# Mixer and mixture of experts: routing weights of the first two groups widened in float32 and transposed, their bfloat16 parts made a pass later

## The edit

For the first two units and the first two groups, `w_ps` is no longer made from `route`: VectorE (group 0) and ScalarE (group 1) write each float32 weight 32 times side by side (`wide`), and TensorE transposes that. The three parts of these units and the table `spread` are made in the second pass. The same is done at the start of the second half for the last unit. Beside this, the second unit's addition comes before the first step, the low part of the gate weights moves to GpSimd, some of ScalarE's splits of expert weights come in another order, the third unit's transpositions one step earlier, and the dummy matmuls number 14 and 5 where they were 12 and 3.

```diff
             def widen(u):                                   # ScalarE
+                act.wait_ge(mask_ready, u.n + 1)
+                for t in range(u.tiles):
+                    last = nc.scalar.activation(wide[u.slot][1][:, t], chosen[:, u.tile + t, EG:2 * EG, None].to_broadcast([P, EG, QI]), ACT.Copy)
+                last.then_inc(widened, 1)
...
-            for part in range(2):
+            for part in range(3):
                 split_high(0, part, 0)
-            spread_experts()
-            split_high(0, 2, 0)
             decay_factors(1, factors[1])
+            split_high(1, 0, 1)
             norm_h(first)
             invert(second)
             take_h(first)
-            split_high(1, 0, 1)
-            route_exps(first_routed)
             for part in range(1, 3):
                 split_high(1, part, 1)
+            route_exps(first_routed)
...
-            turn(0, 0, PASSES, {(0, 0): [lambda: take_route(first_routed)],
-                                (0, 2): [lambda: norm_h(second)],
+            turn(0, 0, PASSES, {(0, 2): [lambda: norm_h(second), lambda: widen(first_routed)],
                                 (0, 3): [lambda: take_h(second), lambda: norm_x(third)],
                                 (0, 4): [lambda: route_exps(second_routed), lambda: exps(third), lambda: fetch_silu(0)],
-                                (0, 5): [lambda: take_route(second_routed)]}, split=(2,))
+                                (1, 0): [lambda: widen(second_routed)],
+                                (1, 1): [spread_experts],
+                                (1, 2): [lambda: take_route(first_routed)],
+                                (1, 4): [lambda: take_route(second_routed)]}, split=(2,))
...
+                def turn_wide(t, w):                        # TensorE
+                    return nc.tensor.transpose(w_ps[:, t * P:(t + 1) * P], w.rearrange("p e i -> p (e i)"), ident[:])
+                if p is not None:
+                    pe.wait_ge(widened if slot else wide_ready, p + 1)
+                    for t in range(NT):
+                        last = turn_wide(t, wide[p][slot][:, t])
+                    last.then_inc(w_turned, 1)
+                    return
...
             turn_mixed(first)
-            keep_clock(12)
+            keep_clock(14)
             turn_h(first)
-            keep_clock(3)
+            keep_clock(5)
             logits(first_routed)
...
-            turn_parts(first_routed)
...
-            turn(0, 0, PASSES, {(0, 3): [lambda: logits(second_routed)],
-                                (0, 4): [lambda: turn_kv(third)],
-                                (0, 5): [lambda: turn_parts(second_routed)],
+            turn(0, 0, PASSES, {(0, 3): [lambda: logits(second_routed), lambda: turn_kv(third)],
                                 (1, 0): [first_counts],
+                                (1, 1): [lambda: turn_parts(first_routed)],
+                                (1, 3): [lambda: turn_parts(second_routed)],
                                 (1, 5): [lambda: turn_mixed(third)]},
...
+                    for t in range(u.tiles):                # VectorE, end of choose
+                        of_group = [a[u.slot][:, t, 0:EG, None].to_broadcast([P, EG, QI]) for a in (wts, mask)]
+                        last = nc.vector.scalar_tensor_tensor(out=wide[u.slot][0][:, t], in0=of_group[0],
+                                                              scalar=top_sum[u.slot][:, 1, t:t + 1], in1=of_group[1],
+                                                              op0=ALU.mult, op1=ALU.mult)
+                    last.then_inc(wide_ready, 1)
...
             choose(first_routed)
-            weigh(first_routed)
+            add_mixed(second)
...
-            turn(0, 0, PASSES, {(0, 0): [(add_mixed, second)],
+            turn(0, 0, PASSES, {(0, 0): [(stats_h, second), (keep_chosen, first_routed)],
                                 (0, 1): [(stats_x, third)],
                                 (0, 2): [(h_low, second)],
                                 (0, 3): [(largest, second_routed)],
-                                (0, 4): [(choose, second_routed), (weigh, second_routed)],
+                                (0, 4): [(choose, second_routed), (keep_chosen, second_routed)],
+                                (0, 5): [(weigh, first_routed)],
                                 (1, 0): [(count_first, None), (all_sums, third)],
+                                (1, 1): [(weigh, second_routed)],
```

More of the change, by code:

```diff
@@ L127, in program @@
         route = sb("route", [3 * E, T], BF16)
+        chosen = sb("chosen", [P, HT, E])
+        first_rest = sb("first_rest", [P, NT, E])
+        wide = [[sb(f"wide{i}_{g}", [P, NT, EG, QI]) for g in range(2)] for i in range(2)]
         counts = sb("counts", [P, E])
@@ L181, in program @@
         h_ps = [bank[0], bank[7], bank[7]]
-        logits_ps = [bank[4][:, 0:NT * E], bank[1][:, 0:NT * E], bank[7][:, 256:256 + E]]
+        logits_ps = [bank[1][:, 0:NT * E], bank[1][:, 0:NT * E], bank[7][:, 256:256 + E]]
         first_counts_ps = bank[7][:, 0:E]
         ranks_ps = bank[7][:, 288:288 + 2 * E]
-        parts_ps = [*(bank[i][:, 256:256 + NT * P // 2].bitcast(BF16) for i in (4, 1)),
+        parts_ps = [*(bank[7][:, 256:256 + NT * P // 2].bitcast(BF16) for _ in range(2)),
                     bank[7][:, 384:384 + P // 2].bitcast(BF16)]
@@ L197, in program @@
         wts = [ps.rearrange("p (n e) -> p n e", e=E) for ps in logits_ps]
-        rest = [ps.rearrange("p (n e) -> p n e", e=E) for ps in
-                (bank[4][:, 128:128 + NT * E], bank[1][:, 128:128 + NT * E], bank[7][:, 448:448 + E])]
+        rest = [first_rest, first_rest, bank[7][:, 448:448 + E].rearrange("p (n e) -> p n e", e=E)]
         replaced = [ps.rearrange("p (n e) -> p n e", e=E) for ps in
-                    (bank[4][:, 64:64 + NT * E], bank[1][:, 64:64 + NT * E], bank[7][:, 480:480 + E])]
+                    (bank[1][:, 64:64 + NT * E], bank[1][:, 64:64 + NT * E], bank[7][:, 480:480 + E])]
         def y_tile(t):
@@ L224, in program @@
         mask_ready, ranks_ready, parts_ready, parts_turned, route_ready = sem("mask_ready"), sem("ranks_ready"), sem("parts_ready"), sem("parts_turned"), sem("route_ready")
+        last_weighed, wide_ready, widened = sem("last_weighed"), sem("wide_ready"), sem("widened")
         h_hi_kept, h_lo_kept, counted = sem("h_hi_kept"), sem("h_lo_kept"), sem("counted")
@@ L404, in _ @@
                 power(u, u.first_norm)
+            pool.wait_ge(gate_hi_ready, 1)
+            pool.tensor_tensor(gate_lo[:], gate_sb[:], gate_hi[:].bitcast(F32), ALU.subtract).then_inc(gate_ready, 1)
             split_low(0, 0, 0)
@@ L435, in _ @@
             turn(0, 0, PASSES, {(0, 0): [lambda: power(second, second.second_norm)],
-                                (0, 2): [lambda: power(third, third.first_norm)]}, split=(2,))
+                                (0, 1): [lambda: power(third, third.first_norm)]}, split=(2,))
             def tiles_beside(it, k):
@@ L547, in take_route, with widen @@
                 nc.scalar.activation(route[:, bass.ds(u.tile * P, cols)], fr, ACT.Copy).then_inc(route_ready, 1)
+            def widen(u):
+                act.wait_ge(mask_ready, u.n + 1)
+                for t in range(u.tiles):
+                    last = nc.scalar.activation(wide[u.slot][1][:, t], chosen[:, u.tile + t, EG:2 * EG, None].to_broadcast([P, EG, QI]), ACT.Copy)
+                last.then_inc(widened, 1)
             def fetch_silu(n):
@@ L629, in _ @@
                 turn(0, it, WHOLE, tiles=tiles_beside, split=(1, 2) if it < TURNS - 1 else (1,))
-            turn(1, 0, WHOLE, {(0, 0): [lambda: take_route(later_routed(LATER[-1]))]}, split=(2,))
+            turn(1, 0, WHOLE, {(0, 2): [lambda: take_route(later_routed(LATER[-1]))]}, split=(2,))
             with act.Fori(1, TURNS - 1) as it:
@@ L684, in logits @@
             def logits(u):
+                if u.slot == 1:
+                    pe.wait_ge(mask_ready, 1)
                 if u is first_routed:
@@ L718, in turn_parts @@
                 pe.wait_ge(parts_ready, u.n + 1)
+                if u.slot < 2:
+                    pe.wait_ge(counted, 1)
+                    pe.wait_ge(route_ready, u.n)
                 to = parts_ps[u.slot]
@@ L742, in project, with weights @@
                 last.then_inc(ready, 1)
-            def weights(n, half, p, group):
+            def weights(n, half, p, slot, group, fresh=False):
                 pe.wait_ge(t1_ready, n + 1)
-                nc.tensor.matmul(w_ps[:, columns(p)], spread[:].rearrange("p e i -> p (e i)")[:, bass.ds(group * P, P)],
-                                 route[:, tokens_of(half, p)], start=True, stop=True).then_inc(w_turned, 1)
+                def turn_wide(t, w):
[6 more added lines that the diff above has]
+                    return
+                pe.wait_ge(tables_ready, 1)
+                pe.wait_ge(route_ready, NT + (HT - fresh if half else 0))
```

(54 more changed lines are left out.)

## What the kernel has to compute

```python
x = x + wkv(w, u, layernorm(x), ctx)         # 16 x 64 x 256: a decayed running mean over 64 positions
h = layernorm(x).reshape(1024, 256)
probs = softmax(h @ gate_w)                  # 32 experts
w, sel = top_k(probs, 8); w = w / w.sum()
# every expert takes its first C = 512 tokens, in token order
y_e = (silu(xg @ w_gate[e]) * (xg @ w_up[e])) @ w_down[e]     # 256 -> 96 -> 256
x = x + sum over chosen e of w * y_e
```

## Baseline

| what | before |
|---|---|
| median of 3 runs (range) | 258.68 us (258.53 to 258.70) |
| the profiled execution | 258.54 us, its span 256.8 us |
| granted TensorE clock, mean | 0.98 |
| TensorE busy | 239.4 us, 93% |
| VectorE busy | 136.3 us, 53% |
| ScalarE busy | 131.7 us, 51% |
| GpSimd busy | 151.2 us, 59% |

### One profiled run, no edit

One profiled execution on the slowest core, in us unless ns is written; L12 is line 12 of the kernel. 1 busy time (PEld: TensorE's weight loads), 2 busy tenths in 40 slices (PEclk: granted clock), 3 DMA queues, 4 the chain that ended last, 5 costly groups with the idle time before them and its releaser, 6 DMA issues.

```text
span 256.8 us, 4299 instructions
## 1 busy us (share of the span) xinstructions
PE 239.4 (93%) x1406; PEld 200.7 (78%) x1406; DVE 136.3 (53%) x349; ACT 131.7 (51%) x242; POOL 151.2 (59%) x140
## 2 busy tenths in 40 slices
PE   5657799899999999999999999999999999999993
PEld 2423689798798887888888778888888888888883
DVE  4598676574749836972886544242424242424243
ACT  1886656535595469358654722253535353434410
POOL 5127742339768694879476232385868586868630
PEclk9858999999999999999999999999999999999999
DMA  6941561000511505060504100001414141600002
GB/s 195 279 130 36 161 177 40 16 0 5 138 46 41 160 12 172 10 177 27 158 28 127 57 4 0 0 0 46 142 49 140 43 140 41 194 33 0 3 0 82
DMA packets 38413, 19.96 MB, mean 78 GB/s; under 512 B 29944, under 2 KB 38392, under 8 KB 38392
## 3 DMA queue, kind: packets, MB, share of 16 engines
q1 hardware_dynamic: 37544, 19.27, 26.3%
q10 hardware_dynamic: 848, 0.43, 0.6%
HBM read 18.65 MB, written 1.05 MB: 77 GB/s over the span
## 4 chain that ended last, share of the span: by engine, by line
PE 81%; DVE 6%; ACT 4%; issue 4%; POOL 2%; DMA 1%; DVEq 0%; POOLq 0%; ACTq 0%
PE bank L740 49%; PE bank L761 25%; PE bank L698 2%; PE bank L747 2%; DMA x_sb<-in_x_dram 1%; ACT normed L501 1%; DVE t_sb L1130 1%; PE bank L657 1%; PE bank L666 1%; PE bank L681 1%; POOL wlo L388 1%; DVE stats L919 1%; POOL rstd L396 1%; ACT bank L490 1%; ACT keys L490 1%
## 5 line engine op out<-in xcount | busy, mean ns | idle before, releaser
L417 POOL TENSOR_TENSOR t_lo<-t_sb,t_hi 128x512 fp32r<-128x512 f32 (+1 forms) x53 | 61.9, 1168 | 76.8 <-ACT t_hi L597 75.0
L740 PE MATMUL bank<-h_hi,whi 128*128 128x512 f32 (+1 forms) x216 | 84.8, 392 | 0.7 <-DVE t_sb L1130 0.5
L388 POOL TENSOR_TENSOR wlo<-raw,whi 128x768 fp32r<-128x768 f32 x42 | 77.3, 1842 | 13.6 <-ACT whi L560 13.2
L740 PE MATMUL bank<-h_hi,wlo 128*128 128x512 f32 (+1 forms) x216 | 79.9, 370 | 0.0
L740 PE MATMUL bank<-h_lo,whi 128*128 128x512 f32 (+1 forms) x216 | 79.7, 369 | 0.0
L597 ACT ACTIVATE t_hi<-t_sb 128x512 fp32r<-128x512 f32 (+1 forms) x54 | 31.4, 582 | 83.9 <-DVE t_sb L1130 83.7
L1124 DVE TENSOR_TENSOR t_sb<-bank,s_sb 128x512 f32<-128x512 f32 (+1 forms) x54 | 34.0, 630 | 75.7 <-PE bank L747 37.6
L761 PE MATMUL bank<-whi,t_hi 128*128 128x256 f32 x192 | 49.8, 291 | 0.7 <-ACT t_hi L597 0.7
L761 PE MATMUL bank<-wlo,t_hi 128*128 128x256 f32 x192 | 48.1, 282 | 0.0
L740 PEld LDWEIGHTS bank<-h_hi,wlo 128*128 128x128 f32 x216 | 40.6, 188 | 7.7
L740 PEld LDWEIGHTS bank<-h_hi,whi 128*128 128x128 f32 x216 | 41.1, 190 | 6.1 <-DVE t_sb L1130 1.0
(11 more groups left out here) (112 smaller groups left out, 189.9 us busy)
## 6 DMA issues: line engine op xcount, KB each, us to landing
raw<-in_L_ffn_w_gate_dram SPq DMA_DIRECT2D x14, 384.0 KB
raw<-in_L_ffn_w_up_dram SPq DMA_DIRECT2D x14, 384.0 KB
raw<-in_L_ffn_w_down_dram SPq DMA_DIRECT2D x42, 128.0 KB
out_dram<-x SPq DMA_DIRECT2D x4, 256.0 KB, 2.5
x_sb<-in_x_dram SPq DMA_DIRECT2D x1, 512.0 KB, 7.1
ctx_tile<-in_ctx_dram SPq DMA_DIRECT2D x4, 128.0 KB, 6.4
x_sb<-in_x_dram SPq DMA_DIRECT2D x1, 256.0 KB, 3.3
ctx_sb<-in_ctx_dram SPq DMA_DIRECT2D x1, 256.0 KB, 4.6
```

Source lines behind the costliest of these rows:

```text
L388: pool.tensor_tensor(split_view(wlo, slot, part), raw_parts(slot, part), split_view(whi, slot, part).bitcast(F32), ALU.subtract).then_inc( ...
L417: pool.tensor_tensor(t_lo[k % 2][:, c], t_sb[:, c], t_hi[k % 2][:, c].bitcast(F32), ALU.subtract).then_inc(t_lo_ready, 1)
L740: last = nc.tensor.matmul(ps[:, c], up_weight(w, slot, part, k, j), h[:, k, tokens], start=(i == 0), stop=(i == len(terms) - 1))
```

## Forecast, written ahead of the run

TensorE has work all the time from about 60 us, so only time won ahead of it, in a chain through every engine, counts: -1.2 - 0.3 + 0.8 - 0.7 - 0.2 + 0.2 = -1.4 us, 257.3 us, within 256.2 to 258.3.

## Measured

Run time stayed within half a per cent, down by 0.49%.

The changed kernel takes 257.43 us (median of 7 runs, 257.25 to 258.15) against 258.68 for the kernel before (7 runs beside it): a ratio of 0.9951, 95% interval 0.9941 to 0.9961. That is 1.25 us less, where 1.4 were forecast. The profiled execution took 257.40 us.

A forecast was written before the change was run, and what follows sets the result against it.

The forecast's parts named there:

- The routing weights' way to the first product: Chain from the first routing weights to the first gating product: product starts at 30.4 instead of 31.61, 1.2 us won.
- The second unit's norm: Norm of the second unit: no longer carries the addition, only the new 0.4 us normalisation; 0.3 us won.
- The split of slot 1's expert weights: ScalarE ahead of the first unit's norm: split waits for the landing at about 21.65, takes 0.83; chain 0.8 us late.
- The third unit: First pass: transpositions one step earlier, against ScalarE's 1.14 us wait, with 0.55 us of widening added; 0.7 us net won.
- the widening: ScalarE in the first pass: 0.55 us of added work, an estimate, set against the gain from the third unit's transpositions.
- The second pass: Second pass, with the splits and the table of spreads: takes back 0.2 us.
- The half boundary: Boundary between the halves: perhaps 0.2 us won.
- The danger that the prediction named: Later landing, VectorE nearly full in second pass: norm loses 1.2, pass 1.5, other gains off the path; about 259.4 us.

## Looking back

### Why the prediction was right, and which of its sizes were off

The kernel became 0.49% faster (257.43 against 258.68 us; ratio 0.9951, 0.9941 to 0.9961). The prediction said 257.3 us. **The main cause is the least conspicuous line of the change: the third unit's key and context transpositions, one step earlier.** With that line put back the changed kernel took 259.09 us, 1.66 us more than with it and 0.15% more than the kernel before; that line alone, in the kernel before, gave 257.93 us, a ratio of 0.9966 (0.9955 to 0.9977). The widened routing weights, from which the change has its name, shortened their own chain as forecast, but what was moved along with them cost as much.

The terms of the sum, one by one, with what the two traces (the kernel before and the changed one) and the runs show:

- **The routing weights' way to the first product: forecast 1.2 us won, measured 1.1.** From the end of the mask of chosen experts to the first gating product 2.64 us became 1.55. A normalisation, three splits, a transposition, a copy and a matmul went from between; two wide products (0.61 us together, as estimated) and the second unit's addition stand there instead.
- **The second unit's norm: forecast 0.3 us won, measured 0.44.** From the first to the second gating product 3.02 us became 2.58, since the addition had moved ahead.
- **The split of slot 1's expert weights, set ahead of the first norm on ScalarE: forecast 0.8 us lost, measured 1.0 in the traces and 0.75 in whole times (roughly 0.2 to 1.3).** The mechanism is as predicted, but the transfer was taken to land at about 21.65 us and landed at 21.93. ScalarE stands still until then, splits for 0.84, and the norm, whose scale was there at 22.07, starts at 22.70; before it started at 21.66. With only this split put back behind the norm the kernel took 256.64 us. In that run 0.22 us of the gain is covered, because TensorE is still at the dummy matmuls when the norm is done. This one reordered line takes most of what the shorter routing chain gives.
- **The third unit: forecast 0.7 us won, measured 1.2; this is the term that carries the result, and it was sized too low.** The prediction saw ScalarE's wait of 1.14 us for these transpositions, ahead of two exponentials, a table load and t_hi (the high part of the fifth step's product), and took the widening, 0.55 us by an estimate without a row, and other delays off it. The widening of the first unit took 0.49 us, and ScalarE still had 1.05 us to wait soon after it. From the second gating product to W of the second pass (W makes the spread weights of a step) 14.00 us became 12.81, so 1.2 us were won there; with these transpositions put back it is 14.03. In whole times the line is worth 1.66 us inside the change (roughly 1.2 to 2.1) and 0.88 alone (0.6 to 1.2). What the prediction did not see is that two things were due at the same point: t_hi, late because of the transpositions, and the second unit's splits. With the transpositions moved alone TensorE waits 0.37 us for these splits. The change took both away, so the whole lead came through.
- **The second pass: forecast 0.2 us lost, measured 0.86.** It went from 15.66 to 16.52 us. Without the deferred splits, transpositions and copies it took 15.81, and the kernel 256.70 us. So 0.7 us of the loss is the deferred work. TensorE had work for 99% of this pass before (15.52 of 15.66 us), so its transpositions found no gap. The danger that the prediction named, VectorE nearly full there and 1.5 us lost, rested on a wrong reading: VectorE was busy for 9.78 of 15.66 us before and for 11.58 of 16.52 after. The 259.4 us given for that case does not follow from its terms either; with the first two gains kept they add up to about 259.9.
- **The half boundary: forecast 0.2 us won, measured 0.44.** From the last unit's ranks to the first W of the second half 3.51 us became 2.97, and 0.44 of these 0.54 are left at the next W. This is read from the traces only: the four kernels with the new boundary show 2.97 to 2.98, the two with the old 3.51 to 3.52.

The terms as the traces show them give 1.1 + 0.44 - 1.0 + 1.2 - 0.86 + 0.44 = 1.3 us, the difference of the two spans (256.8 and 255.5 us); the medians differ by 1.25. So the forecast of 1.4 was met in part by luck: the third unit and the boundary gave 0.7 us more than foreseen, and the second pass and the split took 0.9 more.

Not settled: how the 0.7 us of the deferred work divide. By the busy times TensorE worked 0.39 us less without it and stood still 0.32 less, most of that a wait of 0.34 us for a split of expert weights on GpSimd; which of VectorE's splits and ScalarE's copies makes that wait was not tried. Nor were the number of dummy matmuls, the move of the gate weights' low part and the other order of the weights' splits tried alone.

### What to carry to other kernels

When a wait goes, ask what else was due at the same point: the same one-line move was worth 0.88 us with a second claimant behind it and 1.66 without. Work that is put off is only free where the engine that bounds the kernel has gaps; moved from a pass in which TensorE waited into one in which it had work for 99% of the time, it cost 0.7 us here. And before an instruction is set ahead of a critical one on the same engine, look up when its data land: one split whose transfer came at 21.93 us held back a norm that could have started at 22.07.

### What the hardware showed that was not expected

A subtraction of 128x64 elements on VectorE took 0.23 us and, a moment later, 0.72, with both inputs and the output in SBUF each time; the fast one writes float32, the slow one bfloat16. VectorE's timeline, and then GpSimd's for the same time:

```profile
46.52 0.23 DVE L1146 TENSOR_TENSOR first_rest<-chosen,parts 128x64 f32<-128x64 f32 x1
46.78 0.20 DVE L1147 CAST parts<-first_rest 128x64 bf16<-128x64 f32 x1
47.01 0.72 DVE L1148 TENSOR_TENSOR parts<-first_rest,parts 128x64 bf16<-128x64 f32 x1
```

```profile
46.91 0.73 POOL L424 TENSOR_TENSOR t_lo<-t_sb,t_hi 128x256 fp32r<-128x256 f32 x1 [1.09 <-ACT t_hi L608]
```

The slow one began while GpSimd's t_lo ran and ended at 47.73, just after that one's end at 47.64; the fast one ran while GpSimd was idle. The second unit's pair repeats it (0.22 and 0.72 us), and so do the two other traces with these operations: all six slow ones began about 0.1 us after a t_lo. In the kernel before, the rest (the first input) lay in PSUM, and the same operation, with the same bfloat16 output, took 0.22 us while GpSimd was at a split of weights (28.38 to 31.97 us):

```profile
30.23 0.22 DVE L1090 TENSOR_TENSOR parts<-bank,parts 128x64 bf16<-128x64 f32 x1
```

So neither the type of the output nor a busy GpSimd is enough by itself; that the slow form would take 0.2 us beside an idle GpSimd no run shows. The Trainium skill says under "GPSIMD Engine Reference", Specifications, that GpSimd shares SBUF interfaces with VectorE and that instructions with two SBUF inputs contend; the trace agrees, and puts the price at about 0.5 us for each such meeting here.

A change of ScalarE's table took 1.28 us, and the activation behind it began 0.02 us after its end (40.41 to 41.69, then 41.71 us). The Trainium skill, "ScalarE: Activation LUTs", What ACT_TABLE_LOAD costs, gives about 1283 ns for the load and 1380 more for a drain; the trace agrees with the first and shows no time for the second.

The first four transpositions took 0.71 or 0.72 us in five of the six traces and 1.10 in that of the changed kernel, while the records give a granted clock of 1.00 from 7.5 to 8.5 us for the kernel before and the changed one alike. The next four, at 11 us, took 1.13 us at a recorded 1.00 (2.4 GHz) in the changed kernel, 1.12 at a recorded 0.50 (1.2 GHz) in the kernel before, and 0.74 at 1.00 in two other traces. So a lower clock that the changed kernel's records do not have would fit; it is not shown. It put the norm's scale 0.4 us later in that execution and did not reach the norm, which waited for the split.
